# Thirty-two of 403 quads of a graph layer's messages scattered row by row, without a permutation

## The edit

In blocks 1 to 8, four even quads of each (32 in all) become direct. For such a quad each edge's own line in the region is computed (`positions` writes it as an integer into `line`), `places`, `permute` and `evict` are left out, and GpSimd scatters the four tiles of `Z` with four indirect DMAs of 128 lines of 392 bytes, where it had two of 120 rows of 1,176 bytes. `Z` gets three buffers instead of two, since it is now read by the DMA: `copy_id` waits for the landing. The chain of small steps at each block's start has 17 links instead of 13 in blocks 1 to 8, and GpSimd prepares eleven small patterns at the start. The first change of order: the first message of an even quad is issued ahead of `rank`, up to turn 142, and others of its messages stand elsewhere in `permute`. The second: the last three chunks of region 0 are gathered earlier, and their one-hots are made after the loop, in five pieces each.

```diff
+DK0, DSTEP, DN, DBLOCKS = (2, 3), 8, 4, range(1, 9)
+DIRECT = [q for b in DBLOCKS for q in range(BQ * b + DK0[b % 2], BQ * b + DK0[b % 2] + DSTEP * DN, DSTEP)]
+DSLOT = {q: d for d, q in enumerate(DIRECT)}
+NZ = 3
...
-        gather_at.update({2 * (NP - 5 + k): NC - BEHIND + k for k in range(BEHIND)})
+        gather_at.update({2 * (max(sum_at) + k): NC - BEHIND + k for k in range(BEHIND)})
...
+                    def among(q):
+                        if q // 2 < EARLY:
+                            return {(0, 1, 1): 1, (1, 0, 1): 2, (1, 2, 0): 3}
+                        return {(0, 0, 1): 0, (0, 2, 0): 1, (1, 0, 1): 2, (1, 2, 0): 3}
...
-                                if beside is not None and (j, t) in ((0, 1), (2, 0)):
-                                    message(beside, 2 * h + j // 2)
+                                if beside is not None and (h, j, t) in among(beside):
+                                    message(beside, among(beside)[h, j, t])
...
+                        if even is not None and m < EARLY:
+                            message(even, 0)
                         rank(2 * m)
-                        if 0 <= 2 * m - 2 < NQ:
+                        if 0 <= 2 * m - 2 < NQ and 2 * m - 2 not in DSLOT:
                             permute(2 * m - 2, 0, even)
                             permute(2 * m - 2, 1, even)
                         elif even is not None:
-                            for j in range(4):
+                            for j in range(m < EARLY, 4):
                                 message(even, j)
...
-                        if m >= 2:
-                            e.wait_ge(s_pB, 2 * m - 2)
+                        if m >= NZ:
+                            e.wait_ge(s_pB, PERM[2 * (m - NZ) + 2])
+                            if landed(m % NZ, 2 * m):
+                                e.wait_ge(s_dr[m % NZ], landed(m % NZ, 2 * m))
...
-                        if 0 <= 2 * m - 2 < NQ:
+                        if 0 <= 2 * m - 2 < NQ and 2 * m - 2 not in DSLOT:
                             evict(2 * m - 2, 0)
                             evict(2 * m - 2, 1)
...
+                        if direct_in(b):
+                            after_link()
+                            link(e.tensor_scalar(parts(0), every(dd[:, 2, :], u), 1.0 / 256, None, ALU.mult))
+                            after_link()
+                            link(e.scalar_tensor_tensor(parts(1), parts(0), -256.0, every(dd[:, 2, :], u), ALU.mult, ALU.add))
...
-                        if next_sum(m) is not None:
+                        if next_sum(m) is not None and m < NP - 2:
                             same_node(0, next_sum(m))
...
+                    same_node(0, NC - BEHIND, PIECES)
+                    same_node(0, NC - BEHIND + 1, PIECES)
...
+                        if q in DSLOT:
+                            if h == 0:
+                                e.wait_ge(s_dst, q + 1)
+                                e.wait_ge(s_l, q + 1)
+                            for t in (2 * h, 2 * h + 1):
+                                e.indirect_dma_start(lines[s], bass.IndirectOffsetOnAxis(
+                                    ap=line[:, DSLOT[q], t:t + 1], axis=0), Zw[:, q // 2 % NZ, 4 * (q % 2) + t, :],
+                                    None).then_inc(s_dr[q // 2 % NZ], 16)
+                        else:
+                            g = 2 * PERM[q] + h
+                            e.wait_ge((s_eA, s_eB)[h], PERM[q] + 1)
+                            e.indirect_dma_start(lines[s], bass.IndirectOffsetOnAxis(
+                                ap=dest[:, 2 * q + h:2 * q + h + 1], axis=0), stw[:, g % NS, :],
+                                None).then_inc(s_sc[g % NS], 16)
```

## What the kernel has to compute

```python
msg = concat([x[dst], edge_attr], axis=1)
h = relu(msg @ W1a.T + b1a) @ W1b.T + b1b         # per edge: 128, then 64
sums = segment_sum(h, src, num_segments=n_nodes)  # scattered to src
agg = sums / maximum(counts, 1.0)
z = relu(concat([x, agg]) @ W2a.T + b2a) @ W2b.T + b2b
out = concat([z, x]) @ Wr.T + br
return layernorm(x + out)
```

## Where the time went without the edit

| | before |
|---|---|
| median of 3 runs | 1855.85 us (1833.39 to 1857.44) |
| profiled execution: time | 1872.07 us |
| profiled execution: span | 1870.4 us |
| mean granted TensorE clock in it | 0.958 |
| TensorE busy | 1615.8 us (86%) |
| VectorE busy | 1395.4 us (75%) |
| ScalarE busy | 1043.9 us (56%) |
| GpSimd busy | 1072.5 us (57%) |
| TensorE in the chain that ended last | 51% |
| VectorE, waits with no known releaser, issue, ScalarE in it | 15%, 12%, 9%, 8% |

### Profiler output for the unedited kernel

The page is one execution under the profiler, slowest core; times in us unless marked ns, Lnnn a source line. Parts: engine busy times, 40 slices in busy tenths (PEclk is TensorE's granted clock), DMA queues, the critical chain, the costliest instruction groups (busy, mean ns, idle before and its releaser), DMA issues.

```text
span 1870.4 us, 42463 instructions
## 1 busy us (share of the span) xinstructions
PE 1615.8 (86%) x13326; PEld 1281.0 (68%) x13326; DVE 1395.4 (75%) x4369; ACT 1043.9 (56%) x2211; POOL 1072.5 (57%) x929
## 2 busy tenths in 40 slices
PE   8898888888887888888888888899989999897797
PEld 5666666666666666666666666677777777676786
DVE  5577777676777777767777677788888888776786
ACT  2566666666666666666666566555545555455122
POOL 2355565555555655555555555667767667656551
PEclk9899999999999999999999899999999999999898
DMA  6454444444444444544544444878888878856897
GB/s 193 129 141 129 134 137 136 132 120 130 133 133 133 134 133 131 140 131 135 141 123 137 131 135 131 256 233 254 265 264 253 264 240 265 252 140 200 324 364 235
DMA packets 135505, 336.22 MB, mean 180 GB/s; under 512 B 36506, under 2 KB 69565, under 8 KB 129016
## 3 DMA queue, kind: packets, MB, share of 16 engines
q0 software_dynamic: 53184, 225.39, 37.7%
q1 hardware_dynamic: 81028, 104.05, 21.2%
q10 hardware_dynamic: 1076, 4.09, 0.9%
HBM read 213.48 MB, written 119.91 MB: 178 GB/s over the span
## 4 chain that ended last, share of the span: by engine, by line
PE 51%; DVE 15%; another core or an unknown queue 12%; issue 9%; ACT 8%; DMA 2%; POOL 1%; DVEq 0%; ACTq 0%; POOLq 0%
PE HH L559 12%; PE MS L568 12%; PE PBk L584 8%; PE PA L584 7%; DVE M L1045 4%; PE RK L597 4%; ACT stg L879 3%; ACT hT L828 3%; DVE OH L1169 2%; DVE pos L1050 2%; PE PA L597 2%; DVE eab L1022 1%; DMA gbuf<-region,idx 1%; PE RK L677 1%
## 5 line engine op out<-in xcount | busy, mean ns | idle before, releaser
L1335 POOL DMA_INDIRECT region<-stg,dest x806 | 938.2, 1164 | 687.5 <-ACT stg L879 495.9
L559 PE MATMUL HH<-eab,pw 128*128 128x512 f32 x806 | 459.4, 653 | 139.1 <-ACT hT L828 104.7
L568 PE MATMUL MS<-W,hT 128*128 128x64 f32 x3224 | 534.2, 267 | 2.3 <-issue 1.9
L568 PEld LDWEIGHTS MS<-W,hT 128*128 128x128 f32 x3224 | 486.9, 198 | 4.4 <-issue 3.0
L1045 DVE TENSOR_SCALAR M<-pos_of,pos 128x384 bf16<-128x384 int16 x1612 | 429.1, 317 | 0.1
L1050 DVE TENSOR_REDUCE pos<-RK 128x4 f32<-128x200 f32 x403 | 147.1, 365 | 360.7 <-remote 238.6
L584 PE MATMUL PA<-Z,M 128*128 128x195 bf16 x2418 | 350.7, 255 | 43.1 <-ACT stg L879 38.0
L879 ACT ACTIVATE stg<-PA 120x585 bf16<-120x585 f32 x403 | 263.8, 655 | 213.8 <-remote 96.2
L584 PE MATMUL PBk<-Z,M 128*128 128x195 bf16 x2418 | 346.2, 252 | 8.8 <-ACT stg L879 7.9
L584 PEld LDWEIGHTS PA<-Z,M 128*128 128x128 bf16 x2418 | 233.0, 111 | 176.2 <-issue 150.2
L879 ACT ACTIVATE stg<-PBk 120x585 bf16<-120x585 f32 x403 | 264.7, 657 | 125.0 <-PE PBk L584 83.2
(11 more groups left out here) (214 smaller groups left out, 1529.9 us busy)
## 6 DMA issues: line engine op xcount, KB each, us to landing
eab<-in_ea SPq DMA_DIRECT2D x201, 256.0 KB
kb<-keyd SPq DMA_DIRECT2D x201, 128.0 KB
pw<-ptab SPq DMA_DIRECT2D x403, 32.0 KB
region<-stg,dest POOLq DMA_INDIRECT x806
gbuf<-in_xt ACTq DMA_DIRECT2D x6, 422.5 KB
ptab<-OH SPq DMA_DIRECT2D x7, 256.0 KB, 3.2
gbuf<-region,idx POOLq DMA_INDIRECT x98
eab<-in_xt SPq DMA_DIRECT2D x12, 130.0 KB
```

Source lines behind the costliest of these rows:

```text
L559: e.matmul(HH[:, :], pw[:, q % 4, :], eab[:, c % NB, at_q:at_q + GE], start=True, stop=True).then_inc(s_h, 1)
L568: ins = e.matmul(MS[:, o:o + D], hT[:, q % 2, 128 * j:128 * j + 128], W[:, W_1B:W_1B + D], start=True, stop=True)
L1335: e.indirect_dma_start(lines[s], bass.IndirectOffsetOnAxis(ap=dest[:, g:g + 1], axis=0), stw[:, g % NS, :], None).then_inc(s_sc[g % NS], 16)
```

## Expected

TensorE was taken to bound the kernel, along with waiting in a loop through ScalarE and VectorE. Savings of 34, 6 and 6 us, less 5 us for added VectorE steps, gave 41 us less: 1815 us, range 1785 to 1843 us.

## Measured

The kernel now needs 4.6% more time.

| | before | after |
|---|---|---|
| median | 1856.53 us (1833.39 to 1864.68, 10 runs) | 1937.35 us (1923.83 to 1950.19, 10 runs) |
| ratio | | 1.0456, 95% interval 1.0411 to 1.0501 |
| span of the profiled execution | 1870.4 us | 1937.7 us |
| mean granted TensorE clock in it | 0.958 | 0.915 |
| busy: TensorE, VectorE, ScalarE, GpSimd | 1615.8, 1395.4, 1043.9, 1072.5 us | 1657.9, 1378.9, 998.8, 1128.1 us |

A forecast was written before the change was run, and what follows sets the result against it.

The forecast's parts named there:

- to catch up: GpSimd in the direct quads' stage: six issues a pair, 7.0 us against 7.7 us, only one pair in four, absorbed.
- The permutation of a direct quad: TensorE in the direct quads' stage: twelve matmuls left out, about 1.05 us on the path, thirty-two times, 34 us saved.
- 6 us more for evictions no longer waited for: Matmuls into the first permutation bank: they waited 0.19 us a turn for evictions, so 32 turns may return 6 us.
- the 40 us of the forecast: Direct quads' removed work: 34 us for permutation matmuls and 6 us for evictions no longer waited for.
- The 6 us for the changes of order: Earlier first message of a quad and earlier sums at the end: 6 us saved.
- the 5 us for the longer chain of small steps: Four or five more small VectorE steps in each of eight blocks: 5 us lost.
- The other side named in the prediction: GpSimd falls behind, ScalarE stops at its third-buffer copy: 2 us in 32 pairs, 64 us lost, 1879 us; slower: 0.05.

## Looking back

### Why the prediction was wrong

**The main cause.** The change puts four indirect scatters on GpSimd where there were two, in 32 quads of 512 edges: 64 instructions more. Sixty-four such scatters added to the kernel before, with nothing taken away, made it 1.0499 times as long (1.0445 to 1.0554), 91 us; the whole change measures 1.0456 (1.0411 to 1.0501). With 4 bytes a row they cost as much (1.0553), with 16 rows instead of 128 too (1.0529), and 64 memsets at the same places, which take GpSimd 77 us where the scatters take 85 us, made it 1.0107 times as long. So an added scatter costs this kernel 1.4 to 1.6 us on average whatever it carries, and about 1 us of that is more than GpSimd's time being taken.

**The step that failed: GpSimd was expected "to catch up".** It was argued that GpSimd, busy for 114 of 200 us, could take six issues in one turn of four, so the added scatters were priced at nothing. As queueing this was nearly right: memsets of about the same length cost 0.3 us each, and with the direct scatters spread over four turns, so that no turn has six, the kernel was as slow (1.0427). The error was to take an issue on an engine with idle time for free. The turns with the four scatters took 10.80 us where they had taken 7.69. In the one of them that was followed ScalarE and VectorE stood still for over 4 us, for TensorE results whose semaphores rose 5.3 to 6.5 us after the recorded ends of their matmuls. Over the stage the results that came more than 3 us late doubled: 96 after, 47 before; 105 with the 64 scatters added, 43 with the memsets.

**What came with it.** After such a halt TensorE often works at the lower clock: the two matmuls into the hidden layer took 2.06 us there, 1.05 us ahead of it. In 160 to 1100 us the granted clock is 0.97 before and 0.90 after; with the added scatters 0.91, with the memsets 0.97. A turn takes one pair of quads through the loop. Turns 16 to 138 of the trace after without any part at half clock (66 of 123) take 7.42 us, those with one (57) 9.49 us; before, 106 take 7.74 us and 17 take 8.40 us. The five kernels with more scatters (the changed one among them) spent 216 to 329 us at half clock, worked out as 2 x (1 - mean granted clock) x span; the three without (the kernel before, the one with memsets, the one without direct quads) 123 to 157 us. By the Trainium skill, "TensorE: Matmul & The Clock Gate", Terms, the penalty is about the throttled time x (1 - K/N); with 172 us more at half clock (329 less 157) that would be an estimate of 86 us, more than the 67 us by which the two traces differ. The traces agree that time at half clock and loss rise together, but part of that time is itself waiting, in which a slow clock costs nothing, so the halts and the clock behind them are not separated here.

**The gain was over-sized too, as far as can be told.** The permutation of a direct quad was priced at 1.05 us on the path, 34 us in all, and 6 us more for evictions no longer waited for. (That took the price of a group of three matmuls, 0.26 us, four times; by the group of six, 0.67 us, it would have been 1.34 us.) The turns that don't halt are each about 0.3 us shorter, 1 us for each direct quad, which looks like the gain. But in the kernel with 64 scatters added, where nothing was taken away, two turns of four are 0.25 and 0.33 us shorter than in the kernel without direct quads on the same chip: the turns beside a halt catch up, whatever was removed. The kernel with the 64 scatters added and the change have the same number of scatters, and differ by the removed work: 1.0499 against 1.0456 is 0.4%, 8 us, and the intervals allow from nothing to 1.4%, 26 us. Against the added scatters of 4 bytes a row and of 16 rows the change is 1.0% and 0.7% faster, 18 and 14 us. All are below the 40 us of the forecast, if an added scatter costs what a direct one costs. Twelve matmuls in a chain that goes on round them through ScalarE and VectorE are not twelve matmuls of time: the next turn waits for its ReLU and its splits all the same. That reading is argued; only the size is measured.

**The 6 us for the changes of order.** The kernel with everything but the direct quads measures 1.0015 (0.9975 to 1.0056): nothing, and at most 5 us by the interval, where 6 us were added; the 5 us for the longer chain of small steps was not seen either, but it was never measured by itself.

**The other side named in the prediction** was a slower kernel by GpSimd's backlog, with ScalarE stopped at its copy into the message buffer until the short rows had landed, 1879 us, at a chance of 0.05. The side and the engine were right, the wait was not: that copy never sat idle in the trace, and with five buffers instead of three the loss stayed (1.0427). The chance was too low for a step that gave GpSimd more instructions than it took from it.

**What stays open.** First, whether each scatter costs or the unbroken series that it stands in. The kernels that lost over 4% have 28 to 50 series of five scatters or more with 0.30 us between them, the others 4 to 8, and most long series have a TensorE result that comes over 3 us late (29 of 29 with the 64 scatters added, 21 of 28 after the change), where of the shorter ones one in twelve has (22 of 265 in the same two kernels); long ones cover more time, though. Spreading the scatters over the turns left 50 long series. No run kept the scatters and broke up the series. Second, why scatters hold TensorE's signals up and memsets don't. By the Trainium skill, "DMA: Bandwidth & Descriptors", SWDGE vs HWDGE vs iDMA, GpSimd writes the descriptors of such a DMA into rings in SBUF, and VectorE can lock it out there in its 2-port modes. Here VectorE did nothing from 706 to 710 us while the others stood still, so that lock does not explain this halt. Scatters that write 16 rows cost as much as those that write 128, so the number of rows doesn't either. It was not tried to keep TensorE at its upper clock through the halts, which would part the two shares of the loss.

### What to carry to other kernels

Price an added GpSimd indirect DMA as an instruction that can hold up everybody, not by its bytes, its rows or GpSimd's idle share: here it cost 1.4 to 1.6 us of the kernel's time on average, more than it lasts (1.03 us). The rewrite that traded twelve short matmuls for two more scatters lost although TensorE is the busiest engine. Look at how many scatters then follow one another without a break: in the slower kernels most series of five or more had a late result of TensorE. The cheap test is to add the new instructions to the old kernel, with nothing taken away, before the rewrite; and a granted clock that falls with an unchanged amount of work says to look for halts ahead of each fall.

### What the runs showed of the hardware that was not expected

- An indirect scatter of 16 rows took GpSimd 933 ns, one of 128 rows 1031 ns, and one of 128 rows of 4 bytes 1031 ns too; the kernel's time rose by 5.3%, 5.0% and 5.5% for 64 of each.
- GpSimd memsets of 1172 ns made VectorE busier (1456.1 us in all, from 1395.4 us) and the kernel only 1.1% longer.
- In the 4 us ahead of a fall of TensorE's clock the engine was busy for 34 to 41% of the time in all eight traces, against 82 to 86% over the stage. Sixty-four scatters more, beside the 806 that were there, were enough to raise the number of such falls from 19 to 34 (it is 16 in the kernel without direct quads, on the same chip).
- Semaphores of TensorE results rose over 3 us after the recorded ends of their matmuls 43 to 47 times in 950 us in the kernels with no scatters added, and 83 to 105 times in the five with more of them.
